# Placing the interaction slots with TensorE in a DLRM recommendation tower, and dropping three matmuls ahead of the last layer 1

## Chip, cores and metric

The kernel runs on the 8 cores of one Trainium2 chip; each core works on 256 of the 2048 samples and no core talks to another. The metric is the device time in microseconds (us) of the slowest core, from one execution of the program.

## The reference, cut to what matters

```python
e = stack([tbl_f[ids[:, f]] for f in range(26)], axis=1)      # (2048, 26, 64), gathered rows
x = layer_norm(dense_t @ Wd.T, gd, bd)                        # (2048, 128)
y = layer_norm(einsum('bnd,ed->bne', e, Ws), gs, bs)          # each gathered row normalised
y = layer_norm(einsum('bne,pn->bep', y, Wsi), gsi, bsi)       # 26 features mixed into 32
T = concatenate([x[:, None, :], swapaxes(y, 1, 2)], axis=1)   # (2048, 33, 128)
Z = einsum('bnd,bmd->bnm', T, T)[:, TRIL_I, TRIL_J]           # 528 pair products
z = layer_norm(Z @ Wl.T, gl, bl)                              # 512, of which 384 are used
h = maximum(concatenate([z[:, :384], dense_t], 1) @ W_top1 + b_top1, 0)   # 512
h = maximum(h @ W_top2 + b_top2, 0)                           # 256
out = h @ W_top3                                              # (2048, 1)
```

## The kernel before, in words

Everything is float32. A core's 256 samples are two streams of 128. A stream is worked on in 9 units (seven of 16 samples, two of 8). The gathered rows of both streams arrive in 26 tiles of 128 rows per stream, grouped into 11 chunks (0 to 10). GpSimd issues the gather, one indirect DMA per tile and stream (L350), and puts a memset of a spacer tile (L357) behind nearly each of them. It waits for no other engine's progress while it does so.

Per chunk c: `transpose_rows` (TensorE, L383) into bank p_rt, `copy_rowsT` (ScalarE, L746), `row_gram` (TensorE, L393) into p_q, `row_variance` (VectorE, L1059 to L1064), `row_rstd` (ScalarE, L752), `scale_rows` (VectorE, L1070). Per unit k: `sum_features` (TensorE, L409, into p_u), then for each of the two halves h `copy_u` (ScalarE, L759), `project` (TensorE, L424, into p_c[h]), `square` (ScalarE, L774), `variance` (VectorE, L1079), `unit_rstd` (ScalarE, L782), `normalise` (VectorE, L1087), `products` (TensorE, L436, into p_z[h]), `stage_products` (ScalarE, L789 and L791, into the tile zst).

Units are joined to 5 interaction blocks: blocks 0, 1 and 2 have 64 samples each (units 0-1, 2-3, 4-5), blocks 3 and 4 have 32 (unit 6; units 7-8). For a block n, `merge` (VectorE, L1100) fills the upper half of the pair products. Then the slots are placed: zst holds, on partitions 32b to 32b+31, the sample b of each group of four; the tile zs needs them on partitions 32j to 32j+31 for the column group j. In the kernel before, VectorE (L1113), ScalarE (L803) and for blocks 3 and 4 GpSimd (L372) do this with 16 small copies per block across partitions, 80 copies in all. Then `interaction_out` (TensorE, L460) multiplies zs by wl in 5 steps m and leaves the block in a PSUM bank, `out_stats` (VectorE, L1120 to L1123), `join_var` (TensorE, L469), `out_rstd` and `norm_out` (ScalarE, L810, L815), `transpose_z` (TensorE, L477 to L480), `copy_zT` (ScalarE, L822; block 3 by VectorE, L1130).

Blocks 0 and 1 are group 0 of the top layers, blocks 2, 3 and 4 are group 1. Per group: a seed matmul with the dense part (L502, L513), `layer1(g, m)` for m = 0 to 3 (L523), relu (VectorE `relu1_first` L1136 for group 0; ScalarE L835 and VectorE L1141 for group 1), layer 2 (`layer2_first(m)` L533 for group 0, `layer2_last(m, half)` L547 for group 1), relu (L1148; L840 and L1153), `layer3(g)` (L564), `copy_y(g)` (ScalarE, L845). SyncE sends y out when both copies are there. `hold_clock` (L556) is a 128x256 matmul by the identity whose result nobody reads; three of them stand ahead of layer 1 of group 1.

The order of the work on each engine is written out by hand, one call after another, and each engine runs its list strictly in that order. All waits are on semaphores, so an instruction that has to wait holds back all that stand behind it on its engine.

Of the kernel before, what the change touches and what calls it, by code (L numbers as in the profile page):

```python
# [8 lines left out]
ACT = mybir.ActivationFunctionType  # L9
# [11 lines left out]
PROJ = 32  # L21
# [21 lines left out]
GS = 4  # L43
# [20 lines left out]
BY_DVE, BY_ACT, BY_POOL = [(0, 1), (0, 1), (0, 1), (0,), (0, 1)], [(2, 3), (2, 3), (2, 3), (1,), (2,)], [(), (), (), (2, 3), (3,)]  # L64
# [46 lines left out]
def build(nc, A, out):  # L111
    with ExitStack() as ctx:
# [99 lines left out]
        out_bank = [p_m, p_m, p_m, p_rt, p_u]  # L212
        h1_bank, h2_bank = [(p_m, p_m), (p_q, p_c[0])], [(p_m, p_m), (p_z[1], p_c[1])]
# [60 lines left out]
        s_zs = sem("slots_placed_by_act")  # L274
        s_zsv = sem("slots_placed_by_dve")
        s_moved = sem("slots_moved_by_gpsimd")
# [61 lines left out]
        def _(pool):  # L338
# [22 lines left out]
            moved = 0  # L361
            for n in (3, 4):
                pool.wait_ge(s_mrg, n + 1)
                first, size, _, _ = block_shape(n)
                for b in BY_POOL[n]:
                    src = zst[PROJ * b:PROJ * b + PROJ, first // GS:(first + size) // GS, b % 2, SLOTS:].rearrange("p g w -> p w g")
                    dst = zs[:, :, first:first + size].rearrange("p c (g b) -> p c b g", b=GS)
                    for j in range(4):
                        w = min(PLACE, USED - PLACE * j)
                        need(pool, s_moved, moved)  # L370
                        moved += 1
                        pool.tensor_copy(dst[PROJ * j:PROJ * j + PROJ, 0:w, b, :],  # L372
                                         src[:, PLACE * j:PLACE * j + w, :]).then_inc(s_moved, 1)

        @blk.tensor
        def _(pe):
# [62 lines left out]

            def interaction_out(n, m=None):  # L440
                first, size, cols, width = block_shape(n)
                if not m:
                    pe.wait_ge(s_zs, n + 1)
                    pe.wait_ge(s_zsv, n + 1)
                    need(pe, s_moved, 4 * sum(len(by) for by in BY_POOL[:n + 1]))
# [4 lines left out]
                    if n == 1:  # L450
                        pe.wait_ge(s_zT, 1)
                    if n == 2:
                        pe.wait_ge(s_y, 1)
                    if n == 3:
                        pe.wait_ge(s_rt, len(CHUNKS))
                    if n == 4:
                        pe.wait_ge(s_u, 2 * UNITS)
# [47 lines left out]
            def seed_last(half):  # L505

                first, size = group_samples(LAST)
                if half == 0:
                    pe.wait_ge(s_prod, len(CHUNKS))
                    pe.wait_ge(s_hp, 2)  # L510
                else:
                    pe.wait_ge(s_t, 2 * UNITS - 1)
# [39 lines left out]
            def hold_clock(i):  # L552

                if i == 0:
                    pe.wait_ge(s_zst, 2 * UNITS)
                pe.matmul(p_z[0][:, 0:256], ident, denseT[:, 0, :], start=True, stop=True)  # L556
# [60 lines left out]
            project(0, 0)  # L617
            fold_bsi(4)
            transpose_rows(2)
            row_gram(2)  # L620
            project(0, 1)
# [3 lines left out]
            products(0, 0)  # L625
            products(0, 1)
            transpose_rows(3)
            project(1, 1)
            row_gram(3)
            products(1, 0)  # L630
            dense_part(0)

            sum_features(2)
            products(1, 1)
            project(2, 0)
            transpose_rows(4)
            row_gram(4)
            dense_part(1)
            project(2, 1)
            interaction_out(0, 0)  # L640
            products(2, 0)
            interaction_out(0, 1)
            interaction_out(0, 2)

            sum_features(3)
# [3 lines left out]
            project(3, 0)  # L649
            join_var(0)  # L650
            project(3, 1)
            transpose_rows(5)
            products(3, 0)
            row_gram(5)
# [7 lines left out]
            interaction_out(1, 1)  # L662
            interaction_out(1, 2)
            row_gram(6)
            interaction_out(1, 3)
            interaction_out(1, 4)
            products(4, 0)
            project(4, 1)
            join_var(1)

            sum_features(5)
            transpose_z(1)
            project(5, 0)
            project(5, 1)
            products(4, 1)
            transpose_rows(7)
            seed_first()
            row_gram(7)
            layer1(0, 0)
            products(5, 0)  # L680
            transpose_rows(8)
            layer1(0, 1)
            row_gram(8)
            products(5, 1)

            sum_features(6)
            transpose_rows(9)
            layer1(0, 2)
            row_gram(9)
            project(6, 0)  # L690
            project(6, 1)
            layer1(0, 3)
# [3 lines left out]
            layer2_first(0)  # L696
            row_gram(10)
            products(6, 0)
            project(7, 0)
            layer2_first(1)  # L700
            products(6, 1)
            project(7, 1)
            layer3(0)

            sum_features(8)
            products(7, 0)
            interaction_out(2, 0)
# [712 lines left out]
```

## Time and profile before

| | |
|---|---|
| device time, median of 3 runs | 125.02 us (124.43 to 125.07) |
| device time of the profiled execution | 124.94 us |
| span of its slowest core (core 1) | 123.1 us |
| spans of its 8 cores | 121.0, 123.1, 121.0, 123.1, 122.7, 121.2, 122.8, 122.8 us |
| mean granted TensorE clock of the cores | 0.958 to 0.986 |
| busy on core 1 | PE 96.7, DVE 76.3, ACT 66.0, POOL 81.0 us |

PE is TensorE (PEld its weight loads), DVE VectorE, ACT ScalarE, POOL GpSimd. The span runs from the first to the last instruction of a core; the device time also holds what lies around it. A granted clock of 1.00 is 2.4 GHz, one of 0.50 is 1.2 GHz. An fp32 matmul of the program stands in the profile as two records. Records that follow one another closely overlap, since the end of a matmul is modelled, so the time that a group of them takes on PE is the distance from its start to the start of the next.

### The profile page before, as it was taken

The page shows a single profiled execution, that of the slowest core. Times are in us where ns is not written, and L with a number is a line of the kernel's source. Part 1 is how long each engine was busy: PE and PEld are TensorE (multiplying, and loading weights), DVE is VectorE, ACT ScalarE, POOL GpSimd, SP SyncE. Part 2 cuts the span into 40 slices and gives each one's busy share as a digit, 9 for nine tenths or more (in the row PEclk, how much of TensorE's full clock was granted, in tenths as well). Part 3 has the DMA queues.
Part 4 walks back from the last instruction along what each step waited for, and adds up shares of the span by engine and source line. Part 5 has one row for each costly group of instructions (what it writes and reads, how often), then busy time and mean ns, then how long its engine had stood idle before and what let it go on. Part 6 is the DMA issues. An engine that isn't in the chain of part 4 may idle for free.

```text
span 123.1 us, 2219 instructions; the slowest of 8 cores (121.0 to 123.1 us)
## 1 busy us (share of the span) xinstructions
PE 96.7 (79%) x737; PEld 63.1 (51%) x737; DVE 76.3 (62%) x202; ACT 66.0 (54%) x198; POOL 81.0 (66%) x119
## 2 busy tenths in 40 slices
PE   0037158999847997969982799989999899779993
PEld 0026015343434684737461725664986775567791
DVE  0569886780682675992489913655897887795011
ACT  3100034105689969944575564289359877686311
POOL 4378889888898888889888998888840004130000
PEclk9999999999999999999998555999999999999999
DMA  3962961116814511101111011111010000000000
GB/s 66 164 184 41 283 173 19 21 21 184 271 27 71 150 21 21 21 13 25 21 21 21 11 21 27 21 21 21 21 19 0 0 3 0 5 0 0 5 0 0
DMA packets 2973, 6.21 MB, mean 50 GB/s; under 512 B 1233, under 2 KB 1490, under 8 KB 2706
## 3 DMA queue, kind: packets, MB, share of 16 engines
q1 hardware_dynamic: 866, 3.60, 10.5%
q0 software_dynamic: 1664, 1.71, 8.5%
q10 hardware_dynamic: 432, 0.76, 2.5%
q8 instruction: 6, 0.10, 0.3%
q14 instruction: 5, 0.04, 0.2%
HBM read 6.06 MB, written 0.00 MB: 49 GB/s over the span
## 4 chain that ended last, share of the span: by engine, by line
PE 52%; DVE 19%; ACT 12%; issue 9%; DMA 6%; ACTq 0%
PE p_c L424 8%; PE p_m L460 7%; PE p_u L409 7%; DMA mix_pack<-mix_pack_in 6%; PE p_q L393 6%; PE p_z L436 5%; PE p_m L589 5%; DVE cvar L1079 3%; ACT csq L774 2%; DVE zs L1113 2%; ACT zs L803 2%; ACT wl L862 2%; PE p_m L533 2%; PE p_rt L383 2%; ACT usb L759 2%
## 5 line engine op out<-in xcount | busy, mean ns | idle before, releaser
L350 POOL DMA_INDIRECT rows<-table_in,idx x52 | 50.8, 977 | 12.0 <-issue 8.7
L357 POOL MEMSET spacer<- 128x512 f32 x48 | 26.0, 542 | 0.1
L424 PE MATMUL p_c<-usb,wcg 128*128 128x512 f32 (+1 forms) x36 | 18.3, 604 | 1.8 <-ACT usb L759 1.7
L1079 DVE TENSOR_REDUCE cvar<-csq 128x16 f32<-128x512 f32 (+1 forms) x18 | 11.1, 624 | 12.0 <-ACT csq L774 11.9
L409 PE MATMUL p_u<-mix,rows_n 128*128 128x192 f32 (+4 forms) x66 | 12.3, 332 | 4.1 <-DVE rows_n L1070 4.0
L1087 DVE TENSOR_TENSOR tx<-p_c,crstd 128x512 f32<-128x512 f32 (+1 forms) x18 | 11.2, 629 | 6.1 <-ACT crstd L782 6.0
L409 PEld LDWEIGHTS p_u<-mix,rows_n 128*128 128x128 f32 x66 | 10.8, 207 | 6.9 <-DVE rows_n L1070 6.1
L759 ACT ACTIVATE usb<-p_u 64x512 f32<-64x512 f32 (+1 forms) x18 | 9.8, 544 | 8.0 <-PE p_u L409 7.8
L372 POOL COPY zs<-zst 32x40 f32<-32x40 f32 (+1 forms) x12 | 3.0, 249 | 16.0 <-DVE zst L1100 15.4
L774 ACT ACTIVATE csq<-p_c 128x512 f32<-128x512 f32 (+1 forms) x18 | 9.8, 548 | 3.5 <-PE p_c L424 3.1
L436 PEld LDWEIGHTS p_z<-tx 128*64 128x64 f32 x256 | 9.3, 136 | 4.6 <-DVE tx L1087 2.4
L436 PE MATMUL p_z<-tx 128*64 128x68 f32 x256 | 11.1, 227 | 0.6 <-DVE tx L1087 0.5
L393 PE MATMUL p_q<-gram,rowsT 128*128 128x128 f32 x52 | 9.8, 322 | 1.9 <-ACT rowsT L746 1.7
L393 PEld LDWEIGHTS p_q<-gram,rowsT 128*128 128x128 f32 x52 | 7.7, 217 | 6.9 <-ACT rowsT L746 4.4
L1113 DVE COPY zs<-zst 32x80 f32<-32x80 f32 (+3 forms) x36 | 10.8, 300 | 0.5
L460 PE MATMUL p_m<-wl,zs 128*64 128x256 f32 x60 | 10.0, 440 | 1.1 <-DVE zs L1113 1.1
L803 ACT ACTIVATE zs<-zst 32x80 f32<-32x80 f32 (+3 forms) x32 | 10.1, 316 | 0.5
L424 PEld LDWEIGHTS p_c<-usb,wcg 128*128 128x128 f32 x36 | 5.8, 196 | 5.3 <-ACT usb L759 3.7
L1059 DVE TENSOR_TENSOR prod<-p_q,rows 128x384 f32<-128x384 f32 (+3 forms) x11 | 5.2, 472 | 4.7 <-PE p_q L393 4.5
L789 ACT ACTIVATE zst<-p_z 128x256 f32<-128x256 f32 (+1 forms) x18 | 6.4, 359 | 3.1 <-PE p_z L436 3.0
L746 ACT ACTIVATE rowsT<-p_rt 128x384 f32<-128x384 f32 (+3 forms) x11 | 4.6, 420 | 5.9 <-PE p_rt L383 5.8
L782 ACT ACTIVATE crstd<-cvar,epscol 128x16 f32<-128x16 f32 (+1 forms) x18 | 5.5, 304 | 3.8 <-DVE cvar L1079 3.6
(139 smaller groups left out, 148.5 us busy)
## 6 DMA issues: line engine op xcount, KB each, us to landing
wl<-wl_in SPq DMA_DIRECT2D x1, 1280.0 KB, 6.3
w<-w_in SPq DMA_DIRECT2D x1, 1280.0 KB, 6.5
rows<-table_in,idx POOLq DMA_INDIRECT x52, 2.5
w<-w_in SPq DMA_DIRECT2D x1, 512.0 KB, 3.6
dense_pack<-dense_pack_in SPq DMA_DIRECT2D x1, 384.0 KB, 7.1
rows_pack<-rows_pack_in ACTq DMA_DIRECT2D x1, 256.0 KB, 3.4
mix_pack<-mix_pack_in ACTq DMA_DIRECT2D x1, 247.0 KB, 7.3
small_pack<-small_pack_in ACTq DMA_DIRECT2D x1, 238.5 KB, 7.3
```

Source lines behind the costliest of these rows:

```text
L350: pool.indirect_dma_start(rows[:, t, h, :], None, A["table"], bass.IndirectOffsetOnAxis(ap=idx[:, n:n + 1], axis=0),).then_inc(s_landed[c] ...
L357: pool.memset(spacer[:], 0.0).then_inc(s_space, 1)
L393: last = pe.matmul(p_q[:, n * P:(n + 1) * P], rowsT[:, n * P:(n + 1) * P], gram[:].rearrange("p a d -> p (a d)"), start=True, stop=True)
L409: last = pe.matmul(p_u[:, (a - FROM[k]) * PROJ:(b + 1 - FROM[k]) * PROJ], rows_n[:, t, :, :].rearrange("p a d -> p (a d)"), mix[:, t % PER ...
L424: pe.matmul(p_c[h][:, 0:w], wcg[:], usb[h][:, 0:w], start=True, stop=True).then_inc(s_c_in, 1)
L436: last = pe.matmul(p_z[h][half:half + 2 * PROJ, at:at + 2 * TW], pair[:, 0:2 * PROJ], pair, start=True, stop=True)
L460: last = pe.matmul(out_bank[n][size * j:size * j + size, 0:width], zs[:, m, first:first + size], wl[:, m, j * width:(j + 1) * width], star ...
L759: act.activation(usb[h][0:D, 0:w], p_u[D * h:D * h + D, 0:w], ACT.Copy).then_inc(s_u, 1)
L774: act.activation(csq[h][:, 0:size], p_c[h][:, 0:size * PROJ].rearrange("p (a b) -> p a b", b=PROJ), ACT.Square, scale=float(PROJ) ** -0.5) ...
L803: last = act.activation(dst[PROJ * j:PROJ * j + PROJ, 0:w, b, :], src[:, PLACE * j:PLACE * j + w, :], ACT.Copy)
L1079: dve.tensor_reduce(cvar[h][:, 0:size], csq[h][:, 0:size], AX.X, ALU.add).then_inc(s_cvar, 1)
L1113: last = dve.tensor_copy(dst[PROJ * j:PROJ * j + PROJ, 0:w, b, :], src[:, PLACE * j:PLACE * j + w, :])
```

## The change

The 80 placing copies become matmuls by slices of the identity: `place_slots(n)` is now a TensorE function with 16 calls per block (four samples b by four column groups j), each 128 rows deep, 32 columns wide and 80 columns long (40 for the small blocks). They write the placed slots to a PSUM bank, and one VectorE copy (`copy_slots`, 96 partitions) and one ScalarE copy (`copy_last_slots`, 32 partitions) bring a block from there to zs. GpSimd has no work left after the gather. Blocks 2 and 3 get other PSUM banks, group 1's layer 1 too. Layer 2 and layer 3 of group 0, with `relu1_first`, `relu2_first` and `copy_y(0)`, move to the very end. The three calls of `hold_clock` go. The hand-written orders of TensorE, ScalarE and VectorE are changed in many places.

```diff
-        out_bank = [p_m, p_m, p_m, p_rt, p_u]
-        h1_bank, h2_bank = [(p_m, p_m), (p_q, p_c[0])], [(p_m, p_m), (p_z[1], p_c[1])]
+        out_bank = [p_m, p_m, p_rt, p_q, p_u]
+        h1_bank, h2_bank = [(p_m, p_m), (p_c[0], p_z[0])], [(p_m, p_m), (p_z[1], p_c[1])]
...
+            def place_slots(n):
+                first, size, _, _ = block_shape(n)
+                pe.wait_ge(s_mrg, n + 1)
+                if n == 0:
+                    pe.wait_ge(s_hp, 2)
+                if n == 1:
+                    pe.wait_ge(s_zT, 1)
+                if n == 2:
+                    pe.wait_ge(s_rt, len(CHUNKS))
+                if n == 3:
+                    pe.wait_ge(s_prod, len(CHUNKS))
+                if n == 4:
+                    pe.wait_ge(s_u, 2 * UNITS)
+                for b in range(GS):
+                    src = zst[:, first // GS:(first + size) // GS, b % 2, SLOTS:].rearrange("p g w -> p w g")
+                    dst = out_bank[n][:, 0:PLACE * size].rearrange("p (c g b) -> p c b g", b=GS, g=size // GS)
+                    for j in range(4):
+                        w = min(PLACE, USED - PLACE * j)
+                        last = pe.matmul(dst[PROJ * j:PROJ * j + PROJ, 0:w, b, :], ident[:, PROJ * b:PROJ * b + PROJ],
+                                         src[:, PLACE * j:PLACE * j + w, :], start=True, stop=True)
+                last.then_inc(s_pl_in, 1)
...
             def seed_last(half):
-                if half == 0:
-                    pe.wait_ge(s_prod, len(CHUNKS))
-                    pe.wait_ge(s_hp, 2)
+                pe.wait_ge(s_hp, 2)
+                if half == 0:
+                    pe.wait_ge(s_t, 2 * UNITS - 1)
                 else:
-                    pe.wait_ge(s_t, 2 * UNITS - 1)
+                    pe.wait_ge(s_zst, 2 * UNITS - 1)
...
+            def copy_last_slots(n):
+                first, size, _, _ = block_shape(n)
+                q, w = 3 * PROJ, USED - 3 * PLACE
+                act.wait_ge(s_pl_in, n + 1)
+                act.activation(zs[q:, 0:w, first:first + size],
+                               out_bank[n][q:, 0:w * size].rearrange("p (c s) -> p c s", s=size),
+                               ACT.Copy).then_inc(s_zs, 1)
...
+            def copy_slots(n):
+                first, size, _, _ = block_shape(n)
+                q = 3 * PROJ
+                dve.wait_ge(s_pl_in, n + 1)
+                dve.tensor_copy(zs[0:q, :, first:first + size],
+                                out_bank[n][0:q, 0:PLACE * size].rearrange("p (c s) -> p c s", s=size)).then_inc(s_zsv, 1)
```

TensorE's order around unit 4, before and after:

```diff
             project(3, 1)
-            transpose_rows(5)
-            products(3, 0)
-            row_gram(5)
-            products(3, 1)
-            transpose_z(0)
-            sum_features(4)
-            project(4, 0)
-            interaction_out(1, 0)
-            transpose_rows(6)
+            transpose_rows(5)
+            row_gram(5)
+            products(3, 0)
+            products(3, 1)
+            transpose_z(0)
+            sum_features(4)
+            place_slots(1)
+            project(4, 0)
+            project(4, 1)
+            transpose_rows(6)
+            interaction_out(1, 0)
```

TensorE's order from the last chunk of rows on, after the change:

```
layer1(0, 2)           transpose_rows(10)   sum_features(7)      row_gram(10)
place_slots(2)         project(7, 0)        products(6, 0)       project(7, 1)
sum_features(8)        layer1(0, 3)         interaction_out(2,0) products(6, 1)
project(8, 0)          products(7, 0)       project(8, 1)        interaction_out(2,1)
products(7, 1)         interaction_out(2,2) place_slots(3)       interaction_out(2,3)
products(8, 0)         interaction_out(2,4) products(8, 1)       interaction_out(3)
join_var(2)            place_slots(4)       seed_last(1)         join_var(3)
interaction_out(4)     transpose_z(2)       seed_last(0)         join_var(4)
transpose_z(3)         layer2_first(0)      transpose_z(4)       layer1(1, 0..2)
layer2_last(0, 0)      layer1(1, 3)         layer2_last(1, 0)    layer2_first(1)
layer2_last(0, 1)      layer2_last(1, 1)    layer3(0)            layer3(1)
```

Before, this stretch held layer2_first(0), layer2_first(1) and layer3(0) between the last chunk and sum_features(8), had layer1(0, 3) ahead of the last chunk, all parts of interaction_out(2) in the same place, and at the end `interaction_out(3), interaction_out(4), join_var(3), transpose_z(2), hold_clock(0), join_var(4), transpose_z(3), seed_last(0), seed_last(1), transpose_z(4), hold_clock(1), hold_clock(2)` and then layer 1 of group 1.

VectorE's order, its two stretches that the prediction speaks of:

```diff
             row_variance(5)
-            merge(1)
-            scale_rows(5)
-            place_slots(1, 0)
-            place_slots(1, 1)
+            scale_rows(5)
+            merge(1)
+            copy_slots(1)
...
             normalise(8, 1)
+            copy_slots(3)
             out_stats(2)
             merge(4)
-            place_slots(4, 0)
-            place_slots(4, 1)
             out_stats(3)
+            copy_slots(4)
+            relu1_first()
             out_stats(4)
             scale_zT(3)
             relu1_high()
+            relu2_first()
             relu2_high()
```

## Rows read from the trace of the kernel before

**Rows 1.** Page, part 1: busy us (share of the span) and instructions, core 1
```profile
PE 96.7 (79%) x737; PEld 63.1 (51%) x737; DVE 76.3 (62%) x202; ACT 66.0 (54%) x198; POOL 81.0 (66%) x119
```
**Rows 2.** Cores: span and mean granted clock
```profile
core 0: 121.0 us, clock 0.972
core 1: 123.1 us, clock 0.958
```
**Rows 3.** Chain that ended last, core 0: start us, us, what
```profile
88.48 0.95 POOL rows L350
...
90.14 3.50 DMA rows<-table_in,idx
...
93.68 0.33 PE p_rt L383
...
94.74 0.95 PE p_m L533 x8
...
97.17 0.89 PE p_m L533 x8
...
99.31 0.53 PE p_m L564 x4
...
104.76 0.26 PE p_z L436 x8
...
106.57 1.30 PE p_rt L460 x40
...
108.04 1.30 PE p_u L460 x40
...
113.15 1.60 PE p_q L523 x12
114.75 0.67 PE p_c L523 x6
```
**Rows 4.** Timeline of POOL, core 1, last gather: start us, us
```profile
89.05 0.95 POOL L350 DMA_INDIRECT rows<-table_in,idx  x1 [0.17 <-issue]
```
**Rows 5.** Timeline of PE, core 1, from the last chunk on: start us, us [idle before]
```profile
95.03 0.27 PE L383 MATMUL p_rt<-rows_pack,rows 128*128 128x128 f32 x1
...
96.49 1.16 PE L533 MATMUL p_m<-h,w 128*128 128x128 f32 x8 [0.46 <-DVE h L1136]
```
**Rows 6.** Windows, core 1: PE, PEld, DVE, ACT, POOL busy, PEclk, DMA, GB/s
```profile
64.00:68.00 4.00, 1.60 (x21) 1.23 (x20) 3.75 (x9) 2.11 (x8) 3.67 (x5) 0.85 0.09 17
68.00:72.00 4.00, 3.32 (x10) 2.42 (x9) 2.66 (x6) 2.56 (x8) 3.67 (x6) 0.50 0.09 16
```
**Rows 7.** Timeline of PE, core 0, unit 4: start us, us, what [idle before, releaser]
```profile
67.72 1.36 PE L409 MATMUL p_u<-mix,rows_n 128*128 128x160 f32 x8 [1.90 <-DVE rows_n L1070]
```
**Rows 8.** Page, part 5, core 1: the placing copies, busy, mean ns
```profile
L372 POOL COPY zs<-zst 32x40 f32<-32x40 f32 (+1 forms) x12 | 3.0, 249 | 16.0 <-DVE zst L1100 15.4
...
L1113 DVE COPY zs<-zst 32x80 f32<-32x80 f32 (+3 forms) x36 | 10.8, 300 | 0.5
...
L803 ACT ACTIVATE zs<-zst 32x80 f32<-32x80 f32 (+3 forms) x32 | 10.1, 316 | 0.5
```
**Rows 9.** Groups by form, core 1: VectorE reads of PSUM, busy, mean ns
```profile
L1059 DVE TENSOR_TENSOR prod<-p_q,rows 128x384 f32<-128x384 f32 x5 | 2.8, 556 | 2.4 <-PE p_q L393 2.2
...
L1059 DVE TENSOR_TENSOR prod<-p_q,rows 128x256 f32<-128x256 f32 x2 | 0.8, 425 | 1.8 <-PE p_q L393 1.8
```
**Rows 10.** Chain that ended last, core 0, its tail: start us, us, what
```profile
110.66 0.12 PE p_u L469 x2
...
110.91 0.46 PE p_q L513 x2
...
112.18 0.92 ACT zT L822 x3
...
116.65 0.44 DVE h L1141
...
118.32 0.36 DVE h L1153
```

More of the change, by code:

```diff
@@ L360, in _ @@
             pool.wait_ge(s_space, spaces)
[L361 to L373, printed above, removed]
         @blk.tensor
@@ L636, in _ @@
             transpose_rows(4)
+            dense_part(1)
             row_gram(4)
-            dense_part(1)
+            place_slots(0)
             project(2, 1)
             interaction_out(0, 0)
+            sum_features(3)
             products(2, 0)
@@ L643, in _ @@
             interaction_out(0, 2)
-            sum_features(3)
+            project(3, 0)
             interaction_out(0, 3)
@@ L658, in _ @@
             sum_features(4)
+            place_slots(1)
             project(4, 0)
+            project(4, 1)
+            transpose_rows(6)
             interaction_out(1, 0)
-            transpose_rows(6)
+            row_gram(6)
             interaction_out(1, 1)
+            products(4, 0)
             interaction_out(1, 2)
-            row_gram(6)
             interaction_out(1, 3)
             interaction_out(1, 4)
-            products(4, 0)
-            project(4, 1)
+            sum_features(5)
             join_var(1)
-            sum_features(5)
-            transpose_z(1)
             project(5, 0)
             project(5, 1)
+            transpose_z(1)
+            transpose_rows(7)
             products(4, 1)
-            transpose_rows(7)
+            row_gram(7)
+            products(5, 0)
             seed_first()
-            row_gram(7)
+            transpose_rows(8)
+            products(5, 1)
             layer1(0, 0)
-            products(5, 0)
-            transpose_rows(8)
+            sum_features(6)
+            row_gram(8)
             layer1(0, 1)
-            row_gram(8)
-            products(5, 1)
-            sum_features(6)
             transpose_rows(9)
+            project(6, 0)
+            row_gram(9)
+            project(6, 1)
             layer1(0, 2)
[L689 to L692, printed above, removed]
             transpose_rows(10)
             sum_features(7)
-            layer2_first(0)
             row_gram(10)
+            place_slots(2)
+            project(7, 0)
             products(6, 0)
-            project(7, 0)
-            layer2_first(1)
+            project(7, 1)
+            sum_features(8)
+            layer1(0, 3)
+            interaction_out(2, 0)
             products(6, 1)
-            project(7, 1)
-            layer3(0)
-            sum_features(8)
+            project(8, 0)
             products(7, 0)
-            interaction_out(2, 0)
-            project(8, 0)
             project(8, 1)
@@ L716, in _ @@
             products(8, 1)
+            interaction_out(3)
             join_var(2)
-            interaction_out(3)
+            place_slots(4)
+            seed_last(1)
+            join_var(3)
             interaction_out(4)
-            join_var(3)
             transpose_z(2)
-            hold_clock(0)
+            seed_last(0)
             join_var(4)
             transpose_z(3)
-            seed_last(0)
-            seed_last(1)
+            layer2_first(0)
             transpose_z(4)
-            hold_clock(1)
-            hold_clock(2)
             layer1(1, 0)
@@ L735, in _ @@
             layer2_last(1, 0)
+            layer2_first(1)
             layer2_last(0, 1)
             layer2_last(1, 1)
+            layer3(0)
             layer3(1)
@@ L1041, in _ @@
             relu2_low()
+            copy_y(0)
             copy_y(1)
@@ L1242, in _ @@
             sum_wl(1)
+            scale_rows(0)
             sum_wl(2)
-            scale_rows(0)
+            sum_wl(3)
             row_variance(1)
-            sum_wl(3)
             scale_rows(1)
@@ L1302, in _ @@
             scale_rows(8)
-            place_slots(2, 0)
             row_variance(9)
-            place_slots(2, 1)
+            variance(6, 0)
             scale_rows(9)
-            variance(6, 0)
-            relu1_first()
+            variance(6, 1)
             normalise(6, 0)
-            variance(6, 1)
             row_variance(10)
             normalise(6, 1)
+            scale_rows(10)
             variance(7, 0)
-            relu2_first()
-            scale_rows(10)
+            copy_slots(2)
+            variance(7, 1)
             normalise(7, 0)
-            variance(7, 1)
+            normalise(7, 1)
             merge(3)
-            normalise(7, 1)
-            place_slots(3, 0)
             variance(8, 0)
```

187 lines of the change are left out of this document (75 added, 112 removed).

## The prediction

> **What bounds the kernel now.** I read the page first. TensorE is the busiest engine, with three quarters of the span, and no other is far behind [rows 1], so a share of busy time decides nothing here. The list of cores comes next: the time is that of the slowest core, and between core 0 and core 1 lie 2.1 us for the same work [rows 2]. So I ask two questions: what sets the end of a quick core, and what makes a slow one late.
>
> The chain of core 0 answers the first. Up to 90 us it runs along POOL's gather; the last chunk of rows lands at 93.64, and TensorE transposes it at 93.68. From there the chain lies on TensorE without a gap up to the last products at 104.76 + 0.26 = 105.02, then goes over ScalarE's placing copies to interaction_out(3) at 106.57, interaction_out(4) at 108.04 and its end at 109.34, and to layer 1 at 113.15 [rows 3]. The gather waits for nobody, so nothing that the change does before 93.64 can shorten core 0. Only the path behind the landing counts there.
>
> For the second: core 1 issues its last gather at 89.05 where core 0 did at 88.48, so its rows should land at about 93.64 + 0.57 = 94.21 (an estimate) [rows 3, 4]. TensorE transposes them only at 95.03 and then waits 0.46 for relu1_first [rows 5]. It is 0.82 behind the gather because its granted clock fell to 0.50 (1.2 GHz) in the window from 68 us on, after one in which TensorE was busy for 1.60 of 4 us and VectorE for 3.75 [rows 6]. What it waited for there is seen in core 0 too: 1.90 us for rows_n, which VectorE makes [rows 7].
>
> **The change part by part.** The profiled execution took 124.94 us with a span of 123.1, so 1.84 us lie around the span; the median of the runs is 125.02, so the sum can be held against either.
>
> *The copies.* VectorE loses 36 copies (10.8 us), ScalarE 32 (10.1), GpSimd 12 (3.0) [rows 8]. VectorE gets 5 copies out of PSUM: 320 elements a partition lie between the 0.425 and 0.556 us of 256 and 384 elements [rows 9], so 3 x 0.49, and 2 of 160 elements at some 0.33: 2.1 us. ScalarE gets five smaller ones, at 0.3 each 1.5 us. VectorE is some 8.7 us and ScalarE 8.6 us lighter; I cost that at nothing by itself and count only what it takes off TensorE's waits.
>
> *The placing matmuls.* Per block 16 calls, so 32 records. The nearest row is interaction_out(3), 40 records of the same width of 32 columns, in 1.30 us [rows 3], 0.0325 each: 32 records give 1.04 if each record costs the same. If the length counts (80 and 40 columns against 128), they give 0.65 and 0.33. I take the middle: 0.85 for a block of 64 samples, 0.70 for one of 32, and keep 0.33 to 1.30 (the whole of the 40 records) for the range. Two of the five blocks are placed before the last landing and are beside the gather; three lie behind it.
>
> *Landing to the last products.* Out go layer2_first twice and layer3(0), 0.95 + 0.89 + 0.53 = 2.37 us. In come layer1(0, 3), which stood ahead of the landing, 0.67, and the placing of blocks 2 and 3, 0.85 + 0.70 [rows 3]. The sum is -0.15. The new waits here (block 2's placing on the last copy of rowsT, its two copies ahead of interaction_out(2)) have products, projections and sum_features(8) between them and their user, some 3 us of TensorE's work. If that cover were gone, the copy of 0.49 and its neighbours in VectorE's list would show as 1 us.
>
> *Last products to the end of interaction_out(4).* Before 109.34 - 105.02 = 4.32 us, with TensorE waiting for copies of both blocks. Now block 3 is placed ahead of the last products and interaction_out(3) can follow them at once: 1.30, join_var 0.12, placing of block 4 0.70, seed_last 0.46, join_var 0.12, interaction_out(4) 1.30, together 4.00 [rows 3, 10]. The merge of block 4 runs beside interaction_out(3), and copy_slots(4), 0.33, beside the seed and the join_var (0.58). relu1_first stands behind copy_slots(4) and ends while interaction_out(4) still runs. That is -0.32.
>
> *To layer 1 of group 1.* Before 3.81 us [rows 3]. join_var(3) now precedes interaction_out(4), so ScalarE does rstd and norm of block 3 under it and not behind it. hold_clock(0) and one seed leave this stretch (seed 0.46 [rows 10]), layer2_first(0), 0.95, comes in front of transpose_z(4). Behind interaction_out(4) TensorE now has the transposition of block 2, a seed, a join_var, a transposition and this layer 2, about 2.1 us, and then transpose_z(4), 0.3: ScalarE's 0.92 for zT begins at 2.4 where it began at 112.18 - 109.34 = 2.84 [rows 3, 10]. I take -0.4, and keep -0.6 to +0.5. hold_clock(1) and (2) stood beside that 0.92 and cost nothing.
>
> *The end.* layer2_first(1) is put between layer2_last(1, 0) and layer2_last(0, 1). The wait there is for relu1_high, 0.44, and layer2_last(1, 0) covers it already, so the whole 0.89 falls on the path. layer3(0), 0.53, stands beside relu2_high, 0.36, and adds 0.17 [rows 3, 10]. relu2_first runs under layer2_last, and copy_y(0) under layer3(1). SyncE's output waits for both copies as before. That is +1.06, and this part makes the kernel slower: before, these three pieces stood in TensorE's busy stretch; what they free there is spent on placing.
>
> Core 0: -0.15 - 0.32 - 0.4 + 1.06 = +0.19 us. For core 1, I add what only the slow cores can win. The wait of 0.46 for relu1_first is gone, since this moves to the end. Of its lag of 0.82 I take back 0.6: scale_rows(5) is now ahead of merge(1), row_gram(5) ahead of the products, and VectorE is lighter, so that the 1.90 of waiting for rows_n shrinks by about 1 us; against that stands the placing of block 1 in the same stretch. So 123.1 + 0.19 - 0.46 - 0.6 = 122.2 us, and with the 1.84 around it 124.1 us.
>
> **A rule that speaks against it.** The rows show matmuls of three widths taking turns already, and interaction_out(3) at 128x32 costs 0.0325 a record with its start and end included [rows 3]. The Trainium skill, TensorEngine Tiling (Array Packing), Key Properties, says that "Changing tiling mode (not just tile) drains the TensorE". By that rule each placing adds a drain before and one behind it, and the next rival is what it would cost.
>
> **The rivals.**
> (a) *Draining decides, slower.* Each of the three placings behind the landing breaks TensorE's stream twice. The price of a break is bounded by one lone record's own duration, 0.27 [rows 5]; 6 x 0.27 = 1.6 us on top of the sum, so 123.8 and 125.7 us. It decides from about 0.2 us a break on. For it: nothing on that stretch is free on TensorE. Against it: the 40 records above are dense. Chance 0.15.
> (b) *The slow cores stay late, no change.* The clock falls again at the same place, since TensorE still waits for rows there, and the placing of block 1 then runs at 1.2 GHz, 1.7 us, less the 0.67 of layer1(0, 3) that left. Then the lag of 0.82 stays or grows to 1.2: 123.1 + 0.19 - 0.46 + 0 to 0.4 gives 122.8 to 123.2, 124.7 to 125.1 us. Chance 0.29.
> (c) *No fall at all.* All cores reach the landing in time, core 1 ends like core 0 with its 0.57 later gather, 121.0 + 0.19 + 0.57 = 121.8: 123.6 us. Chance 0.14.
> (d) *The clock falls in the tail*, where hold_clock stood. TensorE's work from 113.15 on is about 5 us; half of it at 1.2 GHz costs 2.5, so 126.6 us. Against it: the stretch has more work than before, and the windows whose clock fell had far more idle time. Chance 0.06.
> That the copies don't leave VectorE and ScalarE can't be: they are plainly replaced. That their relief shows nowhere is (b).
>
> **How the numbers follow.** The forecast, 124.1 us, has 0.36, (a) 0.15, (b) 0.29, (c) 0.14, (d) 0.06. About 0.5% (0.6 us) is what a measurement of this kernel can tell from no change. Faster by more than that is the forecast and (c), 0.50; within it is (b), 0.29; slower is (a) and (d), 0.21. The range of 122.9 to 125.8 us reaches from (c) with placings at 0.33 instead of 0.70 to 0.85, over (b), to (a); it leaves out (d) and the far ends.
>
> **What would show it.** Right: the 32 records of a placing take 0.7 to 0.9 us on TensorE; the slow cores transpose chunk 10 less than 0.3 us behind its landing; no wait of TensorE for zs stands ahead of interaction_out(3); the time from layer 1 of group 1 to the last copy of y grows by about 1 us. Wrong: a placing of over 1.1 us; TensorE waiting for a copy behind a placing; a granted clock of 0.50 behind 90 us; or a core 0 whose span moves by more than 1 us while the gather ends where it did.

## The result and the profile after

The changed kernel takes 123.75 us (median of 10 runs), the kernel before 125.06 in the same comparison: a ratio of 0.9882, 95% interval 0.984 to 0.9925. It is 1.2% faster. The ratio compares only the fast executions of both kernels, those in which neither half of the chip ran longer than the other at a lower clock. The forecast was 124.1 us against 125.02. The profiled execution took 123.84 us with a span of 122.1.

The page's busy times and the list of cores, first after the change. They answer to [rows 1, 2].

```profile
PE 96.5 (79%) x891; PEld 66.3 (54%) x891; DVE 68.2 (56%) x171; ACT 57.2 (47%) x171; POOL 78.3 (64%) x107
```
```profile
core 0: 122.1 us, clock 0.972
core 1: 120.8 us, clock 0.986
```

TensorE's busy time is the same although it has 154 more records: 160 of the placings, less 6 of hold_clock. VectorE is busy for 8.1 us and ScalarE for 8.8 us less (8.7 and 8.6 were forecast). The cores lie between 120.4 and 122.1 us where they lay between 121.0 and 123.1. Core 0, the slowest now, was one of the quickest before.

TensorE of core 0 after the change, timeline from the last chunk of rows on (start us, us, what, idle before). It answers to [rows 3, 5, 10].

```profile
93.83 0.27 PE L369 MATMUL p_rt<-rows_pack,rows 128*128 128x128 f32 x1
...
95.35 1.35 PE L445 MATMUL p_rt<-zst,rows_pack 128*32 128x80 f32 x32
96.63 0.70 PE L410 MATMUL p_c<-usb,wcg 128*128 128x256 f32 x2
...
103.63 0.78 PE L445 MATMUL p_q<-zst,rows_pack 128*32 128x40 f32 x32
104.34 0.65 PE L459 MATMUL p_rt<-wl,zs 128*64 128x256 f32 x4
...
105.49 0.41 PE L422 MATMUL p_z<-tx 128*64 128x68 f32 x8
105.83 1.30 PE L459 MATMUL p_q<-wl,zs 128*32 128x128 f32 x40
...
108.82 1.30 PE L459 MATMUL p_u<-wl,zs 128*32 128x128 f32 x40
...
111.38 1.08 PE L532 MATMUL p_m<-h,w 128*128 128x128 f32 x8
...
113.55 1.61 PE L522 MATMUL p_c<-zT,w 128*128 128x128 f32 x12 [1.01 <-ACT zT L818]
...
117.30 1.06 PE L532 MATMUL p_m<-h,w 128*128 128x128 f32 x8
...
119.18 0.60 PE L563 MATMUL p_m<-h,small_pack 128*1 128x128 f32 x4
```

A placing of a 64-sample block (L445, 80 columns) takes 96.63 - 95.35 = 1.28 us of TensorE, one of a 32-sample block 104.34 - 103.63 = 0.71. interaction_out(3) follows the last products at once. layer2_first(0) (L532) stands ahead of transpose_z(4), layer2_first(1) between the relus, and a wait of 1.01 us for zT is left.

What a reader should compare are five stretches, the same in every kernel here: from POOL's last gather to TensorE's transposition of the last chunk; from there to the end of the last products; to the end of interaction_out(4); to layer 1 of group 1; to the end of the last copy of y. Each is a difference of two places in the timelines of one core. Over the 8 cores, in us:

| kernel | ratio to before | last gather to last chunk | to last products | to interaction_out(4) | to layer 1 | to copy of y |
|---|---|---|---|---|---|---|
| before | 1 | 2.65 to 5.98 | 11.32; 12.08 to 12.24 | 4.35 | 3.81 | 6.26 |
| after | 0.9882 | 2.46 to 3.99 | 11.80; 12.07 | 4.22 | 3.43 | 6.97 |

The last three stretches are the same in all cores within 0.04 us. The shorter value of the second, 11.32 and 11.80, belongs to the core in which TensorE waited for the rows to land (core 0 before, core 3 after). From the last chunk to the copy of y the slowest core took 26.51 us before (core 1) and takes 26.69 now (core 0): behind the last chunk the change costs 0.18 us. All of the gain is ahead of the last chunk: the latest core transposes it at 93.83 where that was 95.03 us.

How far behind a core comes depends on how long its clock was low. The kernel before, sorted by the mean granted clock from 64 to 80 us:

| core | 5 | 2 | 0 | 3 | 6 | 4 | 7 | 1 |
|---|---|---|---|---|---|---|---|---|
| granted clock, 64 to 80 us | 1.00 | 0.89 | 0.89 | 0.79 | 0.79 | 0.79 | 0.79 | 0.68 |
| last gather to last chunk, us | 2.78 | 2.65 | 3.54 | 3.84 | 4.78 | 4.86 | 4.90 | 5.98 |

Core 0's 3.54 us is a wait for the rows. So a short fall cost nothing at the last chunk, and longer ones 1 to 3 us. Core 3, with a span as long as core 1's, is late in part because its last gather comes at 90.98, the latest of all.

What has changed is seen in the granted clock. Windows of 4 us of the slowest core after the change (PE, PEld, DVE, ACT, POOL busy, PEclk, DMA share, GB/s), against [rows 6]:

```profile
64.00:68.00 4.00, 3.19 (x47) 2.63 (x46) 3.51 (x7) 2.73 (x10) 3.67 (x6) 1.00 0.09 16
68.00:72.00 4.00, 2.88 (x45) 2.49 (x44) 2.10 (x5) 2.48 (x10) 3.51 (x6) 1.00 0.13 23
```

TensorE's clock does not fall between 64 and 80 us, in any of the 8 cores; before, it fell there in 7 of 8. (Between 32 and 48 us it does fall in all 8 cores after the change, behind waits of 1.8 to 2.2 us for rows_n and 1.5 to 1.9 for usb, where it fell in 4 before. No run was made on what that costs. Before, it was no reason for being late: cores 1, 3 and 6 had no such fall.) What was [rows 7] is now, from the timeline of core 0:

```profile
69.73 1.36 PE L395 MATMUL p_u<-mix,rows_n 128*128 128x160 f32 x8 [1.11 <-DVE rows_n L1063]
```

1.11 us of waiting for rows_n where it was 1.90 in core 0 before. The Trainium skill, TensorE: Matmul & The Clock Gate, Part 1, says that throttled is the default state and that activity releases it. That the clock stays up where TensorE is kept busy agrees with this trace and with c1 and c2 below; the default state is not seen here, since the windows from 0 to 4 us, in which TensorE does nothing, show a granted clock of 1.00.

### The profile page after: what moved, and what is told of

The parts are those of the page before. It is cut to its first block, busy times and chain, and to the rows that moved or that the text cites. A ratio compares the mean times of both kernels' runs of the same rounds, so it can differ in the third digit from the quotient of the medians.

```text
span 122.1 us, 2461 instructions; the slowest of 8 cores (120.4 to 122.1 us)
## 1 busy us (share of the span) xinstructions
PE 96.5 (79%) x891; PEld 66.3 (54%) x891; DVE 68.2 (56%) x171; ACT 57.2 (47%) x171; POOL 78.3 (64%) x107
## 4 chain that ended last, share of the span: by engine, by line
POOL 57%; PE 23%; issue 9%; DMA 6%; DVE 2%; ACT 1%; POOLq 0%
POOL rows L349 38%; POOL spacer L356 19%; DMA rows<-table_in,idx 3%; DMA ids_sb<-ids_in 3%; PE p_z L422 2%; PE p_rt L459 2%; PE p_u L395 2%; PE p_c L410 2%; PE p_m L532 1%; PE p_c L522 1%; PE p_m L522 1%; PE p_z L522 1%; PE p_rt L445 1%; PE p_q L459 1%; PE p_u L459 1%
## 5 line engine op out<-in xcount | busy, mean ns | idle before, releaser
L410 PE MATMUL p_c<-usb,wcg 128*128 128x512 f32 (+1 forms) x36 | 18.9, 617 | 2.4 <-ACT usb L760 2.4
L395 PE MATMUL p_u<-mix,rows_n 128*128 128x192 f32 (+4 forms) x66 | 11.1, 309 | 4.7 <-DVE rows_n L1063 4.5
L395 PEld LDWEIGHTS p_u<-mix,rows_n 128*128 128x128 f32 x66 | 9.7, 190 | 7.4 <-DVE rows_n L1063 7.0
L422 PEld LDWEIGHTS p_z<-tx 128*64 128x64 f32 x256 | 10.1, 142 | 3.1 <-issue 1.0
L422 PE MATMUL p_z<-tx 128*64 128x68 f32 x256 | 11.6, 233 | 0.0
L753 ACT ACTIVATE rrstd<-rvar_e 128x6 f32<-128x6 f32 (+3 forms) x11 | 2.2, 204 | 14.3 <-DVE rvar_e L1057 14.3
L369 PEld LDWEIGHTS p_rt<-rows_pack,rows 128*128 128x128 f32 x26 | 3.7, 164 | 5.9 <-issue 3.3
L369 PE MATMUL p_rt<-rows_pack,rows 128*128 128x128 f32 x26 | 5.8, 322 | 1.1 <-DMA rows<-table_in,idx 1.1
L588 PE MATMUL p_m<-wl,fold_w 128*64 128x512 f32 x10 | 6.1, 713 | 0.0
L1063 DVE TENSOR_TENSOR rows_n<-rows,rrstd 128x384 f32<-128x384 f32 (+3 forms) x11 | 5.2, 469 | 1.6 <-ACT rrstd L753 1.6
```

Source lines behind the costliest of these rows:

```text
L369: last = pe.transpose(p_rt[:, n * P:(n + 1) * P], rows[:, lo + n, :, :].rearrange("p a d -> p (a d)"), ident)
L395: last = pe.matmul(p_u[:, (a - FROM[k]) * PROJ:(b + 1 - FROM[k]) * PROJ], rows_n[:, t, :, :].rearrange("p a d -> p (a d)"), mix[:, t % PER ...
L410: pe.matmul(p_c[h][:, 0:w], wcg[:], usb[h][:, 0:w], start=True, stop=True).then_inc(s_c_in, 1)
L422: last = pe.matmul(p_z[h][half:half + 2 * PROJ, at:at + 2 * TW], pair[:, 0:2 * PROJ], pair, start=True, stop=True)
```

## The experiments

Each stands against the kernel before, on one chip with it. What is said of stretches and clocks comes from one profiled execution of each.

### The matmuls that hold the clock

a2_before_no_hold: the kernel before without them.

```diff
-            hold_clock(0)
...
-            hold_clock(1)
-            hold_clock(2)
```

> The kernel before without the three hold_clock matmuls, nothing else changed. My theory: interaction_out(4) to layer 1 stays at 3.8 us, since ScalarE's chain sets it, the clock stays at 2.4 GHz in the tail, and the ratio is 1.000 within 0.004. Rival: the clock falls in the tail without them and the time grows by 1 to 2.5 us, ratio 1.01 to 1.02.

Measured: 1.0005 (0.9977 to 1.0033); interaction_out(4) to layer 1 is 3.82, layer 1 to the copy of y 6.26, in every core. In the kernel before they win nothing and cost nothing.

a1_hold_back: the changed kernel with them.

```diff
             transpose_z(2)
+            hold_clock(0)
...
             transpose_z(4)
+            hold_clock(1)
+            hold_clock(2)
```

> The changed kernel with the three hold_clock matmuls put back, one behind transpose_z(2) and two behind transpose_z(4). My theory: they lie beside ScalarE's copies of zT (0.92 us) and cost or win nothing, so the ratio to the kernel before is 0.988 as the changed kernel's was, within 0.003, and the stretch from interaction_out(4) to layer 1 of group 1 grows by at most 0.3 us from 3.43. Rival: their removal is part of the gain: ratio above 0.993. Second rival: they keep the clock up: then the changed kernel's tail without them would show 1.2 GHz, which its trace does not.

Measured: 0.9925 (0.9894 to 0.9956). interaction_out(4) to layer 1 grows from 3.43 to 3.80, more than I allowed; the other stretches stay. Beside layer2_first(0) there is no room for them. Dropping them is worth 0.37 us of that stretch here (the two ratios alone, 0.9925 and 0.9882, have intervals that overlap), and the forecast that they lie for free beside the wait holds only for the kernel before.

### Layer 2 and layer 3 of group 0 at the end

a3_layer2_mid puts them back. TensorE's part of the edit; relu1_first, relu2_first and copy_y(0) go back with it on VectorE and ScalarE.

```diff
             layer1(0, 2)
+            layer1(0, 3)
             transpose_rows(10)
             sum_features(7)
+            layer2_first(0)
             row_gram(10)
             place_slots(2)
             project(7, 0)
+            layer2_first(1)
             products(6, 0)
             project(7, 1)
+            layer3(0)
             sum_features(8)
-            layer1(0, 3)
...
             transpose_z(3)
-            layer2_first(0)
...
-            layer2_first(1)
             layer2_last(0, 1)
             layer2_last(1, 1)
-            layer3(0)
```

> The changed kernel with layer 2 and layer 3 of group 0 (and their relus and copy of y) put back into TensorE's busy stretch behind the last chunk, and layer1(0, 3) ahead of it, as in the kernel before. My theory: TensorE bounds that stretch, so last chunk to last products grows from 12.07 by 2.37 - 0.67 = 1.7 us, the last chunk is transposed 0.67 later, and layer 1 to the copy of y falls from 6.97 to 6.26; together 1.3 to 1.7 us slower than the changed kernel, ratio to the kernel before 0.998 to 1.002. Rival: that stretch has slack (VectorE and ScalarE set its pace) and the move to the end only cost 0.71 us: ratio 0.980 to 0.984.

Measured: 1.0102 (1.0062 to 1.0141), slower than I said. Last chunk to last products is 13.76, the 1.7 us of the theory to 0.01. To the copy of y it is 6.26 in five cores but 7.82 in cores 1, 3 and 7. Core 1, windows:

```profile
112.00:116.00 4.00, 2.31 (x13) 1.61 (x12) 1.42 (x7) 2.43 (x8) 0.00 (x0) 0.97 0.02 4
116.00:120.00 4.00, 4.00 (x24) 4.00 (x24) 0.00 (x0) 0.38 (x1) 0.00 (x0) 0.61 0.00 0
```

With neither layer 2 nor hold_clock ahead of layer 1, TensorE is busy for 2.31 of 4 us, the granted clock falls towards 0.50 (1.2 GHz) right behind, and the first 12 records of layer 1 take 2.38 us where they take 1.45. In the other five cores it is busy for the same 2.31 us with the same wait of 1.01 ahead of layer 1, and the clock stays at 1.00: the same work can go either way. This was my rival (d), in another kernel than the one I gave it to.

a5_mid_hold is a3 with hold_clock at the places of a1.

> a3_layer2_mid with the three hold_clock matmuls back, so that the tail has them and no layer 2 of group 0. In a3 the tail took 7.82 us in cores 1, 3 and 7 and 6.26 in the other five, at a granted clock of 0.61 to 0.70 for 116 to 120 us in the three. Theory: the idle time of TensorE ahead of layer 1 brings the fall, and hold_clock prevents it: 6.26 in all cores, ratio 1.003 to 1.006 against 1.010. Rival: the fall is chance or comes from the load ahead of it: some cores still take over 7 us.

Measured: 1.0082 (1.0047 to 1.0116). Layer 1 to the copy of y is 6.26 in all 8 cores, at the price of 3.70 for 3.43 ahead of it. No core's clock falls between 108 and 120 us, where it fell in three of a3, so such matmuls seem to hold the clock where TensorE would idle; it is one execution against one, and the gain over a3 is within the noise of the ratios. In the changed kernel, where layer2_first(0) stands in that place, the clock stays at 1.00 from 108 to 120 us in all 8 cores too, by work that has to be done anyway.

a4_layer2_fill moves one piece on from there.

```diff
             transpose_z(4)
+            layer2_first(1)
             layer1(1, 0)
...
             layer2_last(1, 0)
-            layer2_first(1)
             layer2_last(0, 1)
```

> The changed kernel with layer2_first(1) moved from between the two relus to behind transpose_z(4), where TensorE waits 1.01 us for zT. My theory: it fills that wait (0.89 us) and layer 1 of group 1 starts at most 0.1 later, layer 1 to the copy of y falls from 6.97 to about 6.2: 0.7 to 0.9 us faster than the changed kernel, ratio to the kernel before 0.981 to 0.983. Rival: the piece was hidden behind relu1_high anyway and nothing changes: 0.988.

Measured: 0.9827 (0.9794 to 0.9861). Its timeline, core 0:

```profile
111.39 0.25 PE L479 MATMUL p_u<-rows_pack,z 96*128 96x96 f32 x1
111.48 1.08 PE L532 MATMUL p_m<-h,w 128*128 128x128 f32 x8
112.65 1.60 PE L522 MATMUL p_c<-zT,w 128*128 128x128 f32 x12
```

The wait for zT is gone from the last line, layer 1 starts no later (3.43), and to the copy of y it is 6.40 for 6.97. layer2_first(1) between the relus had cost 0.57, not the 0.89 that I counted, and layer3(0) with the rest 0.14.

### The price of a placing

b3_place_twice issues the 16 matmuls of each placing twice.

```diff
-                for b in range(GS):
+                for b in tuple(range(GS)) * 2:
```

> The changed kernel with each placing's 16 matmuls issued twice (the second writes the same values again). My theory: TensorE bounds the way from transpose_rows(8) to the end of interaction_out(4), so the three placings behind the last chunk add 1.28 + 0.71 + 0.71 = 2.7 us there; those ahead of it are hidden by the gather; ratio 1.008 to 1.012. Rival: the copies and VectorE set the pace and less than half of it shows: below 1.000.

Measured: 1.0286 (1.0243 to 1.0328), far over what I said. Last chunk to last products grows by 1.81 and to interaction_out(4) by 0.60, together 2.4 of the forecast 2.7. But the last chunk is also transposed 3.5 to 6.0 us behind the last gather for 2.5 to 4.0: the two placings ahead of it are not hidden by the gather. The clock falls in no core between 64 and 80 us there, so this is their work and not the clock.

b1_dst_dense and b2_src_dense ask why 80 columns cost so much more than 40.

b1's edit of place_slots:

```diff
-                    dst = out_bank[n][:, 0:PLACE * size].rearrange("p (c g b) -> p c b g", b=GS, g=size // GS)
+                    dst = out_bank[n][:, 0:PLACE * size].rearrange("p (b c g) -> p b c g", b=GS, g=size // GS)
```

b2's:

```diff
-                    src = zst[:, first // GS:(first + size) // GS, b % 2, SLOTS:].rearrange("p g w -> p w g")
-                    dst = out_bank[n][:, 0:PLACE * size].rearrange("p (c g b) -> p c b g", b=GS, g=size // GS)
+                    src = zst[:, first // GS:(first + size) // GS, b % 2, SLOTS:]
+                    dst = out_bank[n][:, 0:PLACE * size].rearrange("p (b g c) -> p b g c", b=GS, g=size // GS)
```

In both, copy_slots and copy_last_slots read the bank in its new order and write zs as before.

> The changed kernel with the placing matmuls writing PSUM densely (each call's columns next to one another, not every fourth), and the two copies doing the interleaving; the output is the same. A placing of a 64-sample block takes 1.28 us and one of a 32-sample block 0.71, so the length counts. Theory S: the scattered writes make the columns slow, and dense they take about 0.75 and 0.5 us, 0.5 + 0.2 + 0.2 = 0.9 us less behind the last chunk, ratio 0.981. Theory R: the reads of the moving operand at steps of 68 elements do, and nothing changes here: 0.988. Theory N: neither, the number of columns alone counts.

> As b1_dst_dense, and the moving operand is also read in the order in which it lies in zst (runs of 5 neighbours instead of single elements 68 apart). Theory R: the placings shrink only here, to about 0.75 and 0.5 us, ratio 0.981. Theory S: as b1. Theory N: 1.28 and 0.71 us in both, ratio 0.988; then the four column groups do not run side by side for another reason.

Measured: b1 0.9887 (0.9852 to 0.9923), b2 0.9795 (0.9761 to 0.9829). Timelines of core 1, b1 and then b2:

```profile
94.43 1.35 PE L445 MATMUL p_rt<-zst,rows_pack 128*32 128x80 f32 x32
95.71 0.70 PE L410 MATMUL p_c<-usb,wcg 128*128 128x256 f32 x2
```
```profile
94.62 0.78 PE L445 MATMUL p_rt<-zst,rows_pack 128*32 128x80 f32 x32
95.33 0.70 PE L410 MATMUL p_c<-usb,wcg 128*128 128x256 f32 x2
...
102.33 0.51 PE L445 MATMUL p_q<-zst,rows_pack 128*32 128x40 f32 x32
102.76 0.65 PE L459 MATMUL p_rt<-wl,zs 128*64 128x256 f32 x4
```

Dense writes alone change nothing, 1.28 us. Dense reads bring the placing to 0.71 us, that of a small block from 0.71 to 0.43: theory R. Read 68 elements (272 bytes) apart, the moving operand holds the matmuls up. The Trainium skill, Advanced Engine Details and Errata, Memory Cachelines, says that accesses which each hit another line of 16 bytes in SBUF pay a penalty; b2 agrees. It says too that PSUM accesses that are not contiguous slow matmuls down; b1 shows no such loss, though its scattered reads may cover it, and scattered writes with dense reads were not tried. b2's copies pay for it: VectorE's for a 64-sample block takes 0.72 us where it took 0.48, and it is hidden. The last chunk to interaction_out(4) is 11.23 + 3.95 for 12.07 + 4.22.

### Order, load and clock ahead of the last chunk

b4_dve_load gives VectorE its load back.

```diff
+            def extra_copies(n):
...
+                dve.wait_ge(s_mrg, n + 1)
+                for i in range(8):
+                    link(dve.tensor_copy(extra[:], src[:, 0:PLACE, :]))
...
             copy_slots(0)
+            extra_copies(0)
...
             copy_slots(1)
+            extra_copies(1)
...
             scale_rows(8)
+            extra_copies(2)
```

> The changed kernel with VectorE's load back: 8 copies of 32x80 behind each of copy_slots(0), copy_slots(1) and scale_rows(8), into a tile that nobody reads, 2 to 3 us each time. My theory: VectorE's relief is what feeds TensorE around unit 4, so with the load TensorE idles again at 64 to 70 us, the granted clock falls between 64 and 80 us in most cores, and the last chunk is transposed 0.5 us or more later; ratio 0.992 to 1.000. Rival: the new order of the calls does it, the load is hidden, and the ratio stays at 0.988.

Measured: 1.0397 (1.0345 to 1.0449), 6 us where I expected half to one and a half. 8 copies take 2.5 us, VectorE then comes late with rows_n, the last chunk is transposed 5 to 7.7 us behind the last gather, and to the last products it is over 15 us in seven cores. Core 4, timeline of TensorE:

```profile
96.49 1.21 PE L396 MATMUL p_u<-mix,rows_n 128*128 128x64 f32 x6 [2.34 <-DVE rows_n L1064]
```

Between 64 and 80 us the clock fell in one core only. It fell later, between 96 and 104 us, around that wait of 2.34, in the seven cores with over 15 us (0.79 on the mean of these 8 us); core 3, where it did not, takes 14.38. So the new order cannot bear 24 copies in three bursts of 2.5 us, and VectorE's relief matters too. Whether the clock made the old kernel late, the next two runs tell.

c1_old_order: the changed kernel with the old order in unit 4.

```diff
             transpose_rows(5)
-            row_gram(5)
             products(3, 0)
+            row_gram(5)
             products(3, 1)
...
-            scale_rows(5)
             merge(1)
+            scale_rows(5)
```

> The changed kernel with the old order in unit 4 only: products(3, 0) ahead of row_gram(5) on TensorE, and merge(1) ahead of scale_rows(5) on VectorE. Theory O (order): sum_features(4) waits 1.5 us or more for rows_n instead of 1.11, the clock falls between 68 and 80 us in some cores, ratio 0.991 to 0.997. Theory L (load): the order is worth little, VectorE's lighter load does it, ratio 0.988 within 0.003. After b4_dve_load, which was 6 us slower than the changed kernel, I expect L to be most of it.

Measured: 1.0047 (1.0008 to 1.0085). Four lines exchanged take all of the gain away. Core 1, its timeline and windows:

```profile
70.42 2.50 PE L395 MATMUL p_u<-mix,rows_n 128*128 128x160 f32 x8 [2.65 <-DVE rows_n L1063]
```
```profile
68.00:72.00 4.00, 1.58 (x5) 1.58 (x6) 1.70 (x5) 1.44 (x6) 3.67 (x6) 0.76 0.10 21
72.00:76.00 4.00, 4.00 (x41) 2.61 (x41) 0.55 (x2) 2.11 (x4) 3.50 (x6) 0.81 0.15 25
```

TensorE waits 2.62 to 2.65 us in seven cores (1.90 in core 0, whose clock fell ahead of the wait), and the clock falls between 64 and 80 us in seven cores of eight. Those seven transpose their last chunk 4.4 to 6.0 us behind the last gather. Core 4 has the same wait of 2.65 but keeps its clock at 1.00, and does it after 3.31, as the changed kernel does. A mean clock of 0.89 from 64 to 80 us is enough to be late here, in six of the seven, where it cost nothing in the kernel before; sum_features(4) starts at 69.2 to 71.5 us here and at 67.6 to 68.8 there, which leaves less time to catch up. So the wait by itself costs nothing at the last chunk, and the fall behind it does. Theory O, and I had expected L.

c2_before_filler: the kernel before, with work of no use in that wait.

```diff
+            def fill_wait():
+                for i in range(4):
+                    pe.matmul(p_rt[:, 0:256], ident, denseT[:, 0, :], start=True, stop=True)
...
             transpose_z(0)
+            fill_wait()
             sum_features(4)
```

> The kernel before with four 128x256 matmuls by the identity (1.7 us) into the free bank p_rt ahead of sum_features(4), where TensorE waits 1.90 to 2.5 us for rows_n. Their result is not used. Theory: the clock fall at 68 to 80 us is what makes the slow cores late; with the wait filled it goes away, the last chunk is transposed within 4 us of the last gather in all cores (2.65 to 5.98 before), and the time falls by about 1 us, ratio 0.990 to 0.994. Rival: they are late from work, not from the clock; the fillers add nothing or cost up to 1 us, ratio 1.000 to 1.008.

Measured: 0.9852 (0.9797 to 0.9907). Core 1, timeline and windows:

```profile
66.62 1.99 PE L561 MATMUL p_rt<-dense_pack,rows_pack 128*128 128x256 f32 x8
68.85 1.36 PE L409 MATMUL p_u<-mix,rows_n 128*128 128x160 f32 x8 [0.24 <-DVE rows_n L1076]
```
```profile
68.00:72.00 4.00, 3.08 (x13) 1.71 (x11) 3.89 (x10) 3.46 (x11) 3.60 (x6) 1.00 0.09 16
```

The clock stays at 1.00 from 60 to 84 us in all cores, the last chunk follows the last gather by 2.4 to 4.2 us, and the stretches behind it are those of the kernel before. Four matmuls whose result nobody reads give the kernel before all that the change gave. c1 takes the clock away and c2 gives it back: the clock, not the work, made the slow cores late. The old kernel with only the new order of unit 4, without the placings, was not run, so how much of the gain needs VectorE's relief stays open.

### Both winners together

f1_both is b2_src_dense and a4_layer2_fill in one.

> The changed kernel with both edits that won by themselves: the moving operand of the placings read in the order of zst (b2_src_dense, last chunk to last products 11.23, to the end of interaction_out(4) 3.95) and layer2_first(1) in the wait for zT (a4_layer2_fill, layer 1 to the copy of y 6.40). My theory: the two lie on different stretches of one path and add up, 0.9795 less 0.0053: ratio 0.974, each stretch as in its own run. Rival: with less work TensorE idles and the clock falls in more cores: ratio 0.978 or above.

Measured: 0.975 (0.9698 to 0.9802), 121.97 us. The stretches are 11.23, 3.95, 3.43 and 6.40, each as in its own run, and the cores lie from 118.6 to 120.1 us. It is the fastest kernel of the study, 1.3% ahead of the changed one (0.975 / 0.9882).

## Why the prediction was right

The time was forecast 0.35 us too high, and the direction was right: about 1 us for the slow cores, won ahead of the last chunk. That the number is so near is luck. For a slow core the path behind the last chunk was forecast at 0.19 - 0.46 = -0.27 us and measured at +0.18; its lag was to shrink by 0.6 and shrank by 1.2, from the latest core to the latest core. The two errors cancel. And one sign that I had named for being wrong, a placing of over 1.1 us, did come. Point by point:

- *What bounds a quick core*: the path behind the landing, as forecast, but not its sum. +0.19 was worked out for the core that waits for its rows. Like with like, core 0 before and core 3 after, the path from the last chunk to the copy of y is 25.73 and 26.42 us: +0.69.
- *The placing matmuls*: 0.70 for a small block measured 0.71. 0.85 for a large one measured 1.28, so this term was mis-sized by half; the column count matters more than my middle of two prices allowed, since the operand is read with a step (b2).
- *Landing to last products*, forecast -0.15: between the two cores that waited for the rows it is 11.80 - 11.32 = +0.48. Of the 0.63 between the two, 0.43 is the large placing and 0.01 the small one; the rest was not traced. In the others the wait of 0.46 for relu1_first was saved against it, and it is -0.01.
- *To the end of interaction_out(4)*: forecast -0.32, measured -0.13. The order came as described. join_var(2) takes 0.31 us up to the next piece where I counted 0.12, the seed and join_var(3) 0.08 more each.
- *To layer 1*: forecast -0.4, measured -0.38. That the hold_clock matmuls cost nothing was right for the kernel before (a2) and wrong for the new order (a1: 0.37).
- *The end*: forecast +1.06, measured +0.71. The gap between the relus hides a third of layer2_first(1).
- *The slow cores' lag*: here a step failed. I took the gather at 88.48 in [rows 3] for core 0's last; it is the last but one. In the timeline of POOL of core 0 before, the last is this:

```profile
90.14 0.97 POOL L350 DMA_INDIRECT rows<-table_in,idx  x1 [0.17 <-issue]
```

The 3.50 of DMA in [rows 3] belongs to it. So core 1, with its last gather at 89.05 [rows 4], issued it 1.09 us ahead of core 0, not 0.57 behind, and its lag was not 0.82: it transposed 5.98 us behind its last gather where core 0, waiting for the rows, took 3.54. Core 1 now transposes 3.32 behind its last gather, 2.66 less than before. When the rows of a core land that does not wait for them, the timelines do not show, so my sign of 0.3 us behind the landing cannot be read off.
- *Why it shrinks*: I named the order in unit 4 and the lighter VectorE. c1 shows that the gain is gone without the new order, through the clock; b4 shows that the load on VectorE matters as well. That all cores might keep the clock was my case (c), with a chance of 0.14, and it is what the trace shows between 64 and 80 us; its time of 123.6 was nearer than the forecast, but it rests on the same misread gather and on the same +0.19.
- *Rivals*: (a) fell. interaction_out(2, 2), the piece just ahead of placing 3, takes 0.53 us up to it where its neighbours take 0.43 to 0.49, so the change of width into a placing costs 0.1 us at most, where (a) needed 0.2. The one out of it lies inside the placing's own time, and with dense reads that is 0.43 in all for a small block (b2). (b) did not come. (d) came only in a3.

## What to carry to other kernels

A wait of TensorE can be paid twice: once as itself, and again as a lower clock for the work behind it. Here waits of 1.9 to 2.65 us were followed by a fall in most cores, not in all, and in the kernel before only the cores whose clock was low for long came late. Look at the granted clock behind each long wait, in every core, and put movable work there first, matmuls of no use if there is none. When an engine falls behind a paced stream of data, find the last issue of the stream in the timeline of each core, and measure the lag from there. And compare like with like: a core that waits for data has another path behind it than one that does not.

## What the runs showed of the hardware

- Reads of a matmul's fp32 moving operand at steps of 272 bytes: 32 records of 128x32 weights and 80 columns take 1.28 us, with runs of 5 neighbours 0.71 (b2); scattered writes to PSUM (every fourth element) cost nothing beside that (b1).
- Two orders that differ in four lines differ by 1.7% (0.9882 and 1.0047), through TensorE's clock.
- The same stretch of work in eight cores (TensorE busy for 2.3 of 4 us, a last wait of 1.01) was followed by a lower clock in three of them and not in five (a3).
- Four idle-filling matmuls bring 1.5% (c2), and three others, elsewhere, nothing (a2) or a loss of 0.37 us in their stretch (a1).
